# First stage of a transformer layer: GpSimd normalizes the right halves, constants load later, weights load in larger pieces, three tiles are transposed by DMA

**Profile.** The page is one execution under the profiler, slowest core; times in us unless marked ns, Lnnn a source line. Parts: engine busy times, 40 slices in busy tenths (PEclk is TensorE's granted clock), DMA queues, the critical chain, the costliest instruction groups (busy, mean ns, idle before and its releaser), DMA issues.

```text
span 1448.4 us, 28297 instructions; the slowest of 8 cores (1439.6 to 1448.4 us)
## 1 busy us (share of the span) xinstructions
PE 1398.6 (97%) x9608; PEld 811.4 (56%) x9608; DVE 725.4 (50%) x1414; ACT 635.6 (44%) x1045; POOL 169.9 (12%) x355
## 2 busy tenths in 40 slices
PE   3899999999999999999999999989999999999996
PEld 2665666656656666566566665666444444444443
DVE  4851334444435444432122222223877777787777
ACT  3765555455555555555555565664212212112122
POOL 1111102111121011110210221113000000000000
PEclk9999999999999999999999999999999999999998
DMA  9870225234234332411321576328434334444412
GB/s 255 279 176 8 42 59 124 56 88 92 59 100 68 100 76 61 103 30 23 59 41 23 92 126 101 63 64 247 77 102 141 107 102 119 129 102 109 124 53 93
DMA packets 124953, 140.42 MB, mean 97 GB/s; under 512 B 103824, under 2 KB 104976, under 8 KB 115984
## 3 DMA queue, kind: packets, MB, share of 16 engines
q1 hardware_dynamic: 115616, 101.91, 24.7%
q0 software_dynamic: 9200, 36.70, 15.2%
HBM read 124.96 MB, written 29.36 MB: 107 GB/s over the span
## 4 chain that ended last, share of the span: by engine, by line
PE 90%; DVE 3%; DMA 3%; issue 2%; ACT 1%; SPq 1%; DVEq 0%; ACTq 0%
PE fb L268 29%; PE fb L275 12%; PE sc L427 9%; PE zb L358 9%; PE sc L338 8%; PE zb L415 7%; PE fb L415 7%; PE zb L427 3%; DMA r<-x 2%; PE fb L283 2%; PE fb L290 1%; DMA zs<-ws 1%; PE sc L415 1%; PE sc L268 1%; DVE st L441 1%
## 5 line engine op out<-in xcount | busy, mean ns | idle before, releaser
L732 ACT ACTIVATE ws<-sc,mneg 128x512 bf16<-128x512 f32 (+3 forms) x640 | 395.2, 623 | 399.4 <-PE sc L338 395.8
L268 PE MATMUL fb<-r,ws 128*128 128x512 bf16 x1920 | 478.7, 379 | 3.4 <-ACT ws L710 2.2
L268 PEld LDWEIGHTS fb<-r,ws 128*128 128x128 bf16 x1920 | 184.8, 98 | 174.5 <-issue 7.8
L358 PE MATMUL zb<-ws 128*128 128x129 bf16 x2176 | 228.5, 221 | 0.0
L358 PEld LDWEIGHTS zb<-ws 128*128 128x128 bf16 x2176 | 170.3, 98 | 94.4 <-issue 5.9
L338 PE MATMUL sc<-ws 128*128 128x512 bf16 (+3 forms) x640 | 221.9, 348 | 0.0
L863 POOL TENSOR_TENSOR ws<-ws,tri_sb 128x128 bf16<-128x128 bf16 x256 | 115.3, 454 | 760.6 <-ACT ws L732 760.1
L275 PE MATMUL fb<-ws,r 128*128 128x256 bf16 x1536 | 197.1, 273 | 2.7 <-DVE ws L451 2.6
L495 DVE RECIPROCAL rz<-zb 128x2 f32<-128x2 f32 x128 | 21.8, 170 | 322.3 <-PE zb L358 322.2
L275 PEld LDWEIGHTS fb<-ws,r 128*128 128x128 bf16 x1536 | 149.1, 98 | 37.1 <-issue 5.8
L427 PE MATMUL sc<-r 128*128 128x512 fp8e4 x720 | 160.3, 379 | 0.0
(11 more groups left out here) (103 smaller groups left out, 1175.9 us busy)
## 6 DMA issues: line engine op xcount, KB each, us to landing
r<-x SPq DMA_DIRECT2D x23, 1024.0 KB, 8.4
r<-fwt SPq DMA_DIRECT2D x16, 1024.0 KB, 6.1
out<-ws SPq DMA_DIRECT2D x15, 1024.0 KB, 4.8
zs<-ws SPq DMA_DIRECT2D x64, 128.0 KB, 2.3
r<-wo POOLq DMA_DIRECT2D x16, 512.0 KB, 12.8
ws<-x SPq DMA_DIRECT2D x8, 1024.0 KB, 7.1
ws<-wk POOLq DMA_DIRECT2D x15, 512.0 KB, 5.2
ws<-wq POOLq DMA_DIRECT2D x15, 512.0 KB, 5.6
```

The source lines that it names most:

```text
L268: ins = e.matmul(bank[:], w[:, c * 128:(c + 1) * 128], lnT[:, c, i * 512:(i + 1) * 512], start=(c == 0), stop=(c == NCH - 1))
L358: ins = e.matmul(zb[u % 3][:, (r % 2) * VW:(r % 2) * VW + 129], P[n % NPT][:, r * 128:(r + 1) * 128], V2[(h // 2) % 2][:, j, h % 2, 0:129] ...
L732: e.activation(P[n % NPT][:, c0:512], sc[n % 3][:, c0:512], AF.Exp, bias=mneg[h % 2][:, 0:1], scale=C_ATTN).then_inc(t_exp, 1)
```

**Timings so far.**

| what | value |
|---|---|
| time, median of 3 runs | 1448.9 us (1448.54 to 1450.45) |
| the profiled execution | 1450.25 us |
| its span, slowest core (core 5) | 1448.4 us |
| spans of the 8 cores | 1439.6 to 1448.4 us |
| TensorE busy | 1398.6 us (97%) |
| VectorE, ScalarE, GpSimd busy | 725.4, 635.6, 169.9 us |
| first score of attention (core 5) | 114.68 us |

**Reference program.**

```python
x = x + _layernorm(_L0_attn_ref(_layernorm(x), W_Q, W_K, W_V, W_O, b_Q, b_K, b_V, b_O))
x = x + _layernorm(_L0_ffn_ref(_layernorm(x), weight, bias))
# attention: 16 heads of 128, causal softmax over 2048 positions, model width 2048
q = einsum('bpd,hde->bphe', x, W_Q) + b_Q      # k and v alike
z = einsum('bkhe,bhqk->bqhe', v, softmax(causal(q k^T / sqrt(128))))
out = einsum('bqhe,hed->bqd', z, W_O) + b_O
# ffn: the weight is binarized to its sign times the mean |w| of each row
y = einsum('bsi,oi->bso', x, sign(w) * alpha) + bias
```

**Modification.**

- The right half of each tile is normalized by one GpSimd instruction with the mean and the reciprocal deviation; the small GpSimd shift and the ScalarE instruction are gone.
- Four constants and the first bias are issued behind the fourth tile of x instead of behind the second.
- The weights of the first heads come as four transfers of 1 MB through two staging buffers, instead of eight of 0.5 MB through four.
- Tiles 12, 13 and 14 are transposed by DMAs straight into `lnT`, issued by SyncE behind all loads of x; V of these tiles waits for the DMA. Neither TensorE nor ScalarE has work on these transposes.
- The ring `zst` has three buffers instead of two.
- In head 14, two V groups stand ahead of the group `NQ` (which sums the squares of Q) instead of behind it.

```diff
     if h == H - 2:
-        kn += [("NQ", 0)] + [("VB", i) for i in range(4)]
+        kn += [("VB", 0), ("VB", 1), ("NQ", 0), ("VB", 2), ("VB", 3)]
...
-    wst = [wsf[:, 12352 + i * 1024:12352 + (i + 1) * 1024] for i in range(4)]
-    zst = [WS[:, 32896 + i * 512:32896 + (i + 1) * 512] for i in range(2)]
+    wst = [wsf[:, 12352 + i * 2048:12352 + (i + 1) * 2048] for i in range(2)]
+    zst = [WS[:, b:b + 512] for b in (32896, 33408, 36992)]
...
-               ("T", 9), ("V", 8), ("T", 10), ("V", 9), ("Q", 1), ("T", 11), ("V", 10), ("T", 12), ("V", 11), ("K", 2),
-               ("T", 13), ("V", 12), ("T", 14), ("Q", 2), ("T", 15), ("V", 13), ("V", 14), ("K", 3), ("V", 15), ("Q", 3),
+               ("T", 9), ("V", 8), ("T", 10), ("V", 9), ("Q", 1), ("T", 11), ("V", 10), ("D", 12), ("V", 11), ("K", 2),
+               ("D", 13), ("V", 12), ("D", 14), ("Q", 2), ("T", 15), ("V", 13), ("V", 14), ("K", 3), ("V", 15), ("Q", 3),
...
             if kind == "V":
                 if i == 0:
                     e.wait_ge(a_cast, 4)
-                e.wait_ge(a_ev, 2 * i + 2)
+                if 12 <= i < 15:
+                    e.wait_ge(s_td[i - 12], 16)
+                else:
+                    e.wait_ge(a_ev, 2 * min(i, 12) + 2)
...
-        def apply_right(t):
-            e.wait_ge(a_nmr, t + 1)
-            if t >= 4:
-                e.wait_ge(a_tr, 2 * (t - 4) + 2)
-            e.activation(ln1bf[t % 4][:, 1024:2048], xa[t % 4][:, 1024:2048], AF.Identity, bias=nmr[t % 3][:, 0:1],
-                         scale=rstd[t % 3][:, 0:1]).then_inc(a_apc, 1)
...
     def gpsimd(e):
-        def shift(t):
+        def apply_right(t):
             e.wait_ge(a_rstd, t + 1)
-            if t >= 3:
-                e.wait_ge(a_apc, t - 2)
-            e.tensor_scalar(nmr[t % 3][:], mv2[t % 3][:, 0:1], rstd[t % 3][:, 0:1], -1.0,
-                            ALU.mult, ALU.mult).then_inc(a_nmr, 1)
+            if t >= 4:
+                e.wait_ge(a_tr, 2 * (t - 4) + 2)
+            e.tensor_scalar(ln1bf[t % 4][:, 1024:2048], xa[t % 4][:, 1024:2048], mv2[t % 3][:, 0:1], rstd[t % 3][:, 0:1],
+                            ALU.subtract, ALU.mult).then_inc(a_apc, 1)
...
         def load_weight(p):
-            src = wv_h.ap()[0] if p < 4 else wk_h.ap()[0] if p < 6 else wq_h.ap()[0]
-            c = (p if p < 4 else p % 2) * 1024
-            if p >= 4:
-                e.wait_ge(a_cast, p - 3)
-            e.dma_start(wst[p % 4], src[:, c:c + 1024]).then_inc(s_wst[p], 16)
+            src = (wv_h.ap()[0][:, 0:2048], wv_h.ap()[0][:, 2048:4096], wk_h.ap()[0], wq_h.ap()[0])[p]
+            if p >= 2:
+                e.wait_ge(a_cast, 2 * (p - 1))
+            e.dma_start(wst[p % 2], src).then_inc(s_wst[p], 16)
...
-            if t == 1:
+            if t == 3:
                 for dst, src in ((bqk, bqk_h), (tri, tri_h), (onem, onem_h), (meanw, mean_h)):
                     e.dma_start(dst[:], src.ap()).then_inc(s_const, 16)
                 load_bv(0)
...
+        for t in range(12, 15):
+            e.wait_ge(a_app, t + 1)
+            e.wait_ge(a_apc, t + 1)
+            e.dma_start_transpose(lnT[:, :, t * 128:(t + 1) * 128], ln1bf[t % 4]).then_inc(s_td[t - 12], 16)
         load_fw(0)
         load_fw(1)
```

More of the change, by code:

```diff
@@ L125, in build_program @@
     aacc = r2f[:, 6144:8192]
-    WS = nc.alloc_sbuf_tensor("ws", [128, 36992], BF16)
+    WS = nc.alloc_sbuf_tensor("ws", [128, 37504], BF16)
     wsf = WS.bitcast(F32)
@@ L158, in build_program @@
     rstd = [nc.alloc_sbuf_tensor(f"rstd_{i}", [128, 1], F32) for i in range(3)]
-    nmr = [nc.alloc_sbuf_tensor(f"nmr_{i}", [128, 1], F32) for i in range(3)]
     warm = nc.alloc_sbuf_tensor("warm", [128, 2], F32)
@@ L179, in build_program @@
     s_x0, s_small, s_warm = sem("x0_left"), sem("small"), sem("warm")
-    a_apc, a_nmr = sem("a_apc"), sem("a_nmr")
-    s_wst, a_cast = [sem(f"wst{i}") for i in range(8)], sem("a_cast")
+    a_apc, s_td = sem("a_apc"), [sem(f"td{i}") for i in range(3)]
+    s_wst, a_cast = [sem(f"wst{i}") for i in range(4)], sem("a_cast")
     s_wk, s_wq, s_wv, s_bv = sem("wk"), sem("wq"), sem("wv"), [sem("bv0"), sem("bv1")]
     s_one = sem("ones")
-    s_zw = [sem("zw0"), sem("zw1")]
+    s_zw = [sem("zw0"), sem("zw1"), sem("zw2")]
     s_fw, s_sw = [sem("fw0"), sem("fw1")], [sem("sw0"), sem("sw1")]
@@ L217, in build_program @@
                ("T", 5), ("V", 4), ("V", 5), ("T", 6), ("Q", 0), ("T", 7), ("V", 6), ("V", 7), ("T", 8), ("K", 1),
[2 rows of a table removed]
[2 rows of a table added]
                ("NK", 0), ("FK", 0), ("NQ", 0), ("FK", 1)]
-    stage_a = [key for key in order_a if key[0] != "T"]
+    stage_a = [key for key in order_a if key[0] not in "TD"]
     bank_a = {key: ringA[m % 4] for m, key in enumerate(stage_a[:-4])}
@@ L252, in transposes_a @@
         def transposes_a(t):
+            n = min(t, 12)
             for half in range(2):
@@ L255, in transposes_a @@
                 if t > 1:
-                    e.wait_ge(a_ev, 2 * (t - 2) + half + 1)
+                    e.wait_ge(a_ev, 2 * (n - 2) + half + 1)
                 for c in range(8):
                     cc = half * 8 + c
-                    ins = e.transpose(ta[2 * (t % 2) + half][:, c * 128:(c + 1) * 128],
+                    ins = e.transpose(ta[2 * (n % 2) + half][:, c * 128:(c + 1) * 128],
                                       ln1bf[t % 4][:, cc * 128:(cc + 1) * 128], eye[:])
@@ L367, in tensor @@
                 continue
+            if kind == "D":
+                continue
             if (kind, i) in before_a:
@@ L377, in tensor @@
                     e.wait_ge(a_cast, 6)
-                e.wait_ge(a_ev, 8 * i + 8)
+                e.wait_ge(a_ev, min(8 * i + 8, 26))
             if kind == "Q" and i == 0:
@@ L495, in z_evac @@
             e.reciprocal(rz[half][:].rearrange("p (b e) -> p b e", b=2), zv[u % 3][:, :, 128:129])
-            if half == 0 and gi >= 2:
-                e.wait_ge(s_zw[gi % 2], 16 * (gi // 2))
+            if half == 0 and gi >= 3:
+                e.wait_ge(s_zw[gi % 3], 16 * (gi // 3))
             e.drain()
-            e.tensor_tensor(zst[gi % 2][:, half * 256:(half + 1) * 256].rearrange("p (b e) -> p b e", b=2),
+            e.tensor_tensor(zst[gi % 3][:, half * 256:(half + 1) * 256].rearrange("p (b e) -> p b e", b=2),
                             zv[u % 3][:, :, 0:128],
@@ L550, in stats_a @@
                 e.wait_ge(a_rstd, t - 2)
-                e.wait_ge(a_nmr, t - 2)
+                e.wait_ge(a_apc, t - 2)
             if t == 0:
@@ L753, in scalar @@
         for kind, u in order_a:
-            if kind == "T":
+            if kind == "T" or kind == "D":
                 while ready < min(NT, u + (1 if u < 2 else 2)):
                     rstd_a(ready)
-                    apply_right(ready)
                     ready += 1
-                for half in range(2):
-                    e.wait_ge(a_tr, 2 * u + half + 1)
+                for half in range(2 if kind == "T" else 0):
+                    n = min(u, 12)
+                    e.wait_ge(a_tr, 2 * n + half + 1)
                     e.copy(lnT[:, half * 8:half * 8 + 8, u * 128:(u + 1) * 128],
-                           ta[2 * (u % 2) + half][:, 0:1024].rearrange("p (c q) -> p c q", c=8)).then_inc(a_ev, 1)
+                           ta[2 * (n % 2) + half][:, 0:1024].rearrange("p (c q) -> p c q", c=8)).then_inc(a_ev, 1)
                 for key in late:
@@ L830, in cast @@
         def cast(p):
-            e.wait_ge(s_wst[p], 16)
+            e.wait_ge(s_wst[p // 2], 16)
             dst = wv0 if p < 4 else wk0 if p < 6 else wq0
             c = (p if p < 4 else p % 2) * 1024
-            e.tensor_copy(dst[:, c:c + 1024], wst[p % 4]).then_inc(a_cast, 1)
-        def shift(t):
+            e.tensor_copy(dst[:, c:c + 1024], wst[p // 2 % 2][:, p % 2 * 1024:p % 2 * 1024 + 1024]).then_inc(a_cast, 1)
+        def apply_right(t):
             e.wait_ge(a_rstd, t + 1)
-            if t >= 3:
-                e.wait_ge(a_apc, t - 2)
-            e.tensor_scalar(nmr[t % 3][:], mv2[t % 3][:, 0:1], rstd[t % 3][:, 0:1], -1.0,
-                            ALU.mult, ALU.mult).then_inc(a_nmr, 1)
+            if t >= 4:
+                e.wait_ge(a_tr, 2 * (t - 4) + 2)
+            e.tensor_scalar(ln1bf[t % 4][:, 1024:2048], xa[t % 4][:, 1024:2048], mv2[t % 3][:, 0:1], rstd[t % 3][:, 0:1],
+                            ALU.subtract, ALU.mult).then_inc(a_apc, 1)
         for t in range(NT):
@@ L850, in gpsimd @@
                 e.dma_start(wv1, wv_h.ap()[1]).then_inc(s_wv, 16)
-            shift(t)
+            apply_right(t)
             for p in {0: range(4), 4: (4, 5), 5: (6, 7)}.get(t, ()):
@@ L914, in load_weight @@
         def load_weight(p):
-            src = wv_h.ap()[0] if p < 4 else wk_h.ap()[0] if p < 6 else wq_h.ap()[0]
-            c = (p if p < 4 else p % 2) * 1024
-            if p >= 4:
-                e.wait_ge(a_cast, p - 3)
```

(28 more changed lines are left out.)

**After the run.** The edit cost 1.0% of the run time.

The changed kernel took 1463.15 us in the median of 6 runs (1459.55 to 1470.41), against 1448.97 us for the kernel before. The ratio is 1.0102, with a 95% interval of 1.0086 to 1.0117: slower by about 15 us, where 5.5 us less had been forecast. The slowest core of the profiled execution (core 1) had a span of 1461.1 us, and all eight cores lost: the shortest span was 1453.5 us, where the longest before was 1448.4 us. The first score of attention came at 125.3 to 133.4 us on the eight cores, median 127.8 us, instead of 109.7 to 115.4 us, median 111.5 us: 16.3 us later. The median span of the eight cores grew by 12.7 us (from 1443.2 to 1455.9 us). So all of the loss arises in the first stage, and the rest of the kernel gives some 4 us back.

The account below looks back on a forecast made before the run. TensorE, busy 97% of the span, was taken to set the end. Transposes 2, head 14 2 and earlier tiles 1.5 summed to 5.5 us less: 1443.4 us, between 1436.5 and 1449.5 us.

Parts of the forecast that it names:

- The step that failed: First stage: a DMA transpose lands 4.3 to 6.5 us after issue, so V of tile 14 loses 1 us.
- The way to the other side: First stage: transposes landing at 8 us or later stall V of tiles 12 to 14; 4 us more, 1453 us; slower 0.11.
- GpSimd's price: First stage: a half tile takes 1.0 to 1.6 us on GpSimd, inside VectorE's 4.1 us per tile, off the path.
- the three transposes are worth 2 us in the end: First stage: three transposes of about 1 us leave TensorE's gapless stretch, 3 us; 1 us lost at tile 14, 2 gained.
- The small parts: Head 14's V groups gain 2 us; later constants and larger weight transfers 1.5 us; third zst buffer next to nothing.
- 2 + 1.5 us: 2 us from V groups filling head 14's wait; 1.5 us allowed for early tiles sooner through later constants, larger weight transfers.
- the wait for the squares of Q in head 14: Head 14: TensorE waits 2.5 us once ahead of NQ; two V groups of some 0.9 us fill it, 2 us gained.
- The third output buffer: Ring zst: a third buffer brings next to nothing, since TensorE hardly waits there.

**Why the prediction was wrong.**

The prediction was 1443.4 us, 5.5 us less than before; the kernel took 1463.15 us, about 15 us more.

- **The main cause of the loss is that the DMA transposes ran beside the three weight loads of 2 MB together (`wk1`, `wq1`, `wv1`) that GpSimd issues, and landed late: that of tile 14 after 13.9 to 23.2 us on the eight cores, and on the slowest core that of tile 13 after 26.1 us.** V of these tiles, and all work of TensorE behind it, waited: 15.3 us in one piece on the slowest core, 5.0 to 8.7 us on the others. It was shown by moving the three loads alone: with them issued after the transposes had landed, every transpose landed within 4.2 to 6.0 us on all eight cores and the ratio to the kernel before fell from 1.0102 to 0.9996. About 11 of the 14 us by which the first score came sooner in the median of the eight cores lie behind the last tile's transposes on TensorE, where these waits had been; the other 3 us are GpSimd's last half tiles, which no longer stood behind the issue of the loads. With the three transposes back on TensorE alone the ratio was 0.9997. A kernel with the right halves back on ScalarE agrees: GpSimd issued the loads some 8 us sooner, they met two transposes, those took 31 to 40 us on the slowest core, and the kernel took 1473.45 us.
- **The step that failed** took a DMA transpose to land 4.3 to 6.5 us after its issue, the medians of the last stage, so that V of tile 14 would lose 1 us. The same instruction took 4.2 to 6.0 us here too when no load of GpSimd's queue was in flight, so the price was right for its conditions. The prediction named the other loads on the queues and gave them no price; 13.9 to 26.1 us and waits of 5.0 to 15.3 us stood in its place. In the trace before, on core 5, the three loads could be seen in the very stretch into which the transposes were to go (start us, us, engine, line, operation):

```profile
82.52 0.72 POOL L847 DMA_DIRECT2D ws<-wk  x1 [0.30 <-issue]
86.61 0.58 POOL L849 DMA_DIRECT2D ws<-wq  x1 [0.22 <-issue]
87.19 0.54 POOL L850 DMA_DIRECT2D ws<-wv  x1
```

- The way to the other side that the prediction named, transposes that land late between loads, at 8 us or later, is the one that came. It put 3 us of stall on each of three tiles and 1453 us in the end; the kernel stood for most of the time at one tile, and took 10 us more.
- On this the Trainium skill, in "Advanced Engine Details and Errata", section "X-Bar Transpose (TRN2)", says that transpose DMAs are as fast as regular ones. The trace agrees where they run apart from GpSimd's loads: 4.2 us for the 512 KB of a tile, and 5.4 us for a load of 512 KB of weights before. It doesn't agree where they meet: 23.2 and 26.1 us on the slowest core, where the loads of 512 KB took 10.4 and 16.5 us.
- **GpSimd's price was wrong by more than a factor of two, and GpSimd was not off the path.** The prediction put a half tile at 1.0 to 1.6 us, from a cast of the same shape at 1.04 us, and so beside TensorE's path; it took 3.77 to 4.32 us in all 16 tiles, on core 1, with VectorE idle or busy beside it. A cast reads one tensor and converts it; this instruction also subtracts and multiplies by values held per partition, and its price can't be read off a cast. It nearly fills the 4.1 us that VectorE takes per tile. In the changed kernel TensorE stood 3.5 to 3.9 us at the last tile's right half on all eight cores, so the time freed by the three transposes was spent there, ahead of any wait for a DMA; of the 16.3 us by which the first score was late, 4.7 us had come about by then. With all transposes on TensorE, GpSimd's half tiles alone made the difference between ratios of 0.996 and 0.9997, 5.4 us.
- The Trainium skill, in "GPSIMD Engine Reference", section "4.1 Engine selection", advises VectorE for elementwise work on a tile; it puts GpSimd at about twice the time for operations with two input tensors and at roughly line rate for one. The trace agrees for the cast (1.04 us for 1024 elements of each partition) and not for this operation, which has one input tensor too (3.77 us, against 0.81 us on VectorE for the other half).
- **That the three transposes are worth 2 us in the end was not found.** The prediction counted about 1 us each off a TensorE without gaps, and kept 2 us. With the right halves on ScalarE and the weight loads held back until the transposes had landed, the ratio was 0.996, the same as with the transposes on TensorE. V of tile 13 began 2.0 us earlier in the median, but five of eight cores then waited up to 2.0 us for the weights that had been held back, and 1.0 us was left at the first score; the times, to some 0.16% to either side, do not resolve it. Being gapless after the ninth tile did not make TensorE the only limit of this stretch: the last tile and the next weights come in close behind.
- **The small parts were right, and a little larger than told.** With both the transposes and the right halves as before, the rest of the change took 0.996 of the time before (0.9944 to 0.9977), about 5.8 us less, where 2 + 1.5 us had been forecast. Of these, 2.5 us are the wait for the squares of Q in head 14, which is gone; 1.1 us is the earlier first score in the median (110.4 instead of 111.5 us). The third output buffer had been put at next to nothing, since TensorE hardly waits there. In the kernel before, VectorE waited for a store to free an output buffer in the last head, and TensorE behind it for VectorE's copy of V. On core 5 (us in total, times, longest):

```profile
DVE ws L499 <- DMA zs<-ws: 2.4, 1, 2.4
PE fb L283 <- DVE ws L459: 2.3, 1, 2.3
```

  TensorE's wait at this line was 0.2 to 2.3 us on seven of the eight cores, and with three buffers VectorE's wait for the store is gone; a wait of 0.2 to 2.4 us for the first DMA transposes of the attention outputs stands on seven cores instead. What each of the small parts is worth in the end was not tried.

Put together in ratios, one part after the other: small parts -0.4%, GpSimd's half tiles +0.37%, the DMA transposes beside the weight loads +1.05%, which by construction gives the +1.02% measured. The order matters: with the right halves back on ScalarE, the DMA transposes beside the weight loads cost 1.0172 - 0.996 = 2.1%.

What stays open is why the transposes are held up so much beside these loads. The loads convert float32 to bf16 on the way and are issued on GpSimd's queue; whether the conversion, the queue, or the small packets of the transposes matter was not tried.

**What to carry to other kernels.**

A DMA that frees an engine takes its time from whatever the DMA engines do at that moment, so price it by the other issues in that very stretch and by their kind, not by its median elsewhere; here, moving three loads by 2 to 9 us was worth 15 us. An instruction on another engine is priced by the same operation on that engine, not by one of the same shape. And when a change holds several parts, put the parts back one by one: this one had a gain of 5.8 us inside a loss of 15 us.

**What the hardware showed that was not expected.**

- DMA transposes and weight loads from GpSimd's queue can hold each other up for longer than one after the other would take. In the kernel with the right halves back on ScalarE, the transposes of tiles 13 and 14 and the loads of `wq1` and `wv1` took 41.7 us together on the slowest core (80.8 to 122.5 us); between 85 and 120 us the DMA engines moved 44 to 80 GB/s, a load of 512 KB took 34.1 us and a transpose 39.7 us. Apart from each other the two transposes took some 4.2 us each, and these two loads 16.1 us together in the kernel before (core 5): a sum of 24.5 us. On the other cores it was 17.5 to 35.3 us, on four of all eight more than the sum. Why it differs so from core to core is not known.
- GpSimd's subtract-and-multiply of 128x1024 elements from float32 to bf16 took 3.77 us, its cast of that shape 1.0 us, VectorE's same operation on the other half 0.81 us.
- The wait costs once more behind it. In the changed kernel, core 1, the granted clock was full up to 90 us and half (the level of 1.2 GHz) when TensorE had stood idle (from the left: stretch in us, its length, busy time of TensorE, its weight loads, VectorE, ScalarE and GpSimd, then the granted clock of TensorE as a share of full, the DMA share, and GB/s):

```profile
85.00:90.00 5.00, 4.41 (x29) 2.67 (x28) 4.46 (x8) 1.19 (x3) 4.78 (x3) 1.00 0.99 119
...
105.00:110.00 5.00, 0.00 (x0) 0.00 (x0) 0.00 (x0) 0.00 (x0) 0.00 (x0) 0.50 1.25 153
110.00:115.00 5.00, 3.17 (x16) 2.21 (x17) 0.00 (x0) 0.00 (x0) 0.00 (x0) 0.50 1.10 303
```

The first 16 multiplications behind the wait took 3.57 us at the half clock, the next 16 of the same shape 1.97 us. On the other seven cores the 16 behind the wait took 3.57 us too.
